# Where a graph network's dense rows are transposed: beside the Gram matrix or between two batch norms

## The edit

Ahead of the diff's details: the Gram products of a dense pair's two groups stand in two places of TensorE's list instead of one, and each is followed by four transposes into the PSUM tile PN. ScalarE copies PN to one of two tiles HC, which reuse the memory of early edge tiles, and SyncE stores HC in `hin_tab` in the turned layout, a slot later than it stored HI. Between the norms a dense pair is loaded straight into HT; only edge pairs are still transposed. HT and ZT have two sets, the first products of pair j stand ahead of the second products of pair j-1, and the loops are unrolled.

```diff
@@ -103,6 +103,10 @@
     def group_rows(table, g):
         return table[bass.ds(g * GR, GR), :].rearrange("(p j) d -> p j d", j=4)
+    def turned_group(g):
+        return hin_tab[g * GR:(g + 1) * GR, :].rearrange("(p j) d -> p (j d)", j=4)
     def edge_rows(table, base, tile, nt):
...
@@ -468,6 +473,8 @@
...
     R2 = two("R2", [P, 4, D])
+    HC = [t[:, :, :].rearrange("p k d -> p (k d)") for t in (runs_w, ef_w4)]
     XDW = [sb(ctx, f"a_XD{k}", [P, 2, 4, D]) for k in range(2)]
...
@@ -545,13 +553,18 @@
...
             def hin_store(s, b):
-                sp.wait_ge(ln2.normed, 2 * s + b + 1)
                 if is_e(s):
+                    sp.wait_ge(ln2.normed, 2 * s + b + 1)
                     i, nt = number(s), SUB[b]
...
                         sp.dma_start(edge_rows(table, base, first_tile(i, b), nt), HI[b][:, 0:nt, 0:D]).then_inc(hin_st[b], 16)
-                else:
-                    sp.dma_start(group_rows(hin_tab, 2 * number(s) + b), HI[b][:, :, 0:D]).then_inc(hin_st[b], 16)
+            def dense_store(s, b):
+                if not is_e(s):
+                    q = 2 * number(s) + b
+                    sp.wait_ge(d_copy, q + 1)
+                    sp.dma_start(turned_group(q), HC[b]).then_inc(hd_st[b], 16)
             def x_load(s, b):
...
@@ -656,6 +669,9 @@
...
                     features(0)
+                if sl.step > 1:
+                    for b in range(2):
+                        dense_store(sl.step - 2, b)
                 for hop, i in sl.its[:1]:
...
@@ -666,14 +682,16 @@
...
                     m_store(IT - 1)
-            for b in range(2):
-                hin_store(NS - 1, b)
+            for s in (NS - 2, NS - 1):
+                for b in range(2):
+                    dense_store(s, b)
             sp.wait_ge(zeroed, 16 * len(padded))
...
                 sp.wait_ge(hin_st[b], hin_need(NS))
+                sp.wait_ge(hd_st[b], 16 * PAIRS)
                 sp.wait_ge(m_x1_st[b], 16 * (IT // 2))
...
@@ -828,13 +846,18 @@
...
-            def gram_dense(s):
-                for b in range(2):
-                    pe.wait_ge(ln2.normed, 2 * s + b + 1)
-                    for k in range(4):
-                        last = nc.tensor.matmul(PG[:, 0:D + 1], HI[b][:, k, 0:D], HI[b][:, k, 0:D + 1], start=False, stop=False,
-                                                skip_group_check=True)
-                    last.then_inc(gr, 1)
+            def gram_dense(s, b):
+                pe.wait_ge(ln2.normed, 2 * s + b + 1)
+                for k in range(4):
+                    nc.tensor.matmul(PG[:, 0:D + 1], HI[b][:, k, 0:D], HI[b][:, k, 0:D + 1], start=False, stop=False,
+                                     skip_group_check=True)
+                q = 2 * number(s) + b
+                pe.wait_ge(*((d_copy, q) if q else (mask_set, 1)))
+                if s >= slots[GAP[1]].step - 1:
+                    pe.wait_ge(free_out, 1)
+                for k in range(4):
+                    last = nc.tensor.transpose(PN[:, k * P:(k + 1) * P], HI[b][:, k, 0:D], ident[:, :])
+                last.then_inc(d_turn, 1)
             def gram_mean(i):
...
@@ -876,6 +899,7 @@
...
                     pe.wait_ge(free_set, 1)
+                    pe.wait_ge(d_copy, 2 * d_before(s - 1))
                     nc.tensor.transpose(PN[0:NT, 0:P], free[:, :], ident[:, :]).then_inc(free_turned, 1)
...
@@ -894,6 +918,8 @@
...
                     hop_prod(hop, i)
+                if s and not is_e(s - 1):
+                    gram_dense(s - 1, 0)
                 for hop, i in sl.its[1:]:
...
@@ -902,10 +928,11 @@
...
                 if s and not is_e(s - 1):
-                    gram_dense(s - 1)
+                    gram_dense(s - 1, 1)
                 for hop, i in sl.its[1:]:
                     hop_prod(hop, i)
-            gram_dense(NS - 1)
+            for b in range(2):
+                gram_dense(NS - 1, b)
             gram_mean(IT - 1)
...
@@ -972,8 +999,14 @@
             def hin(s, b):
                 after(act, hin_st[b], hin_need(s))
-                after(act, gr, 2 * d_before(s) - 1 + b)
+                after(act, d_turn, 2 * d_before(s) - 1 + b)
                 ln2.act_apply(act, s, b, X1[b], HI[b][:, :, 0:D])
+            def hin_turned(s, b):
+                q = 2 * number(s) + b
+                act.wait_ge(d_turn, q + 1)
+                after(act, hd_st[b], 16 * number(s))
+                nc.scalar.activation(HC[b], PN[:, :], AF.Copy).then_inc(d_copy, 1)
             def r1_rows(s, b):
...
@@ -1017,6 +1050,8 @@
...
                     h0(s, b)
+                if s > 1 and not is_e(s - 2):
+                    hin_turned(s - 2, 1)
                 if s:
...
@@ -1035,6 +1070,8 @@
...
                         ln1_apply(s + 1, b)
+                if s and not is_e(s - 1):
+                    hin_turned(s - 1, 0)
                 if k + 1 < len(slots) and slots[k + 1].its and slots[k + 1].its[0] == (hops[0], 0):
...
@@ -1052,8 +1089,11 @@
...
             ln2.act_std(act, NS - 1)
+            hin_turned(NS - 2, 1)
             for b in range(2):
                 hin(NS - 1, b)
+            for b in range(2):
+                hin_turned(NS - 1, b)
...
         def _(dve):
...
@@ -1406,113 +1447,110 @@
...
     HI = [sb(ctx2, f"b_HI{b}", [P, 4, D]) for b in range(2)]
-    HT = [sb(ctx2, f"b_HT{b}", [P, 512]) for b in range(2)]
-    ZT = [[sb(ctx2, f"b_Z{c}{b}", [P, 512]) for b in range(2)] for c in range(2)]
+    HT = [[sb(ctx2, f"b_HT{r}{b}", [P, 512]) for b in range(2)] for r in range(2)]
+    ZT = [[[sb(ctx2, f"b_Z{r}{c}{b}", [P, 512]) for b in range(2)] for c in range(2)] for r in range(2)]
     Y = [sb(ctx2, f"b_Y{b}", [P, 512]) for b in range(2)]
     BP = [ps(ctx2, f"b_BP{b}") for b in range(2)]
-    BQ = [ps(ctx2, f"b_BQ{b}") for b in range(2)]
+    BQ = [[ps(ctx2, f"b_BQ{b}") for b in range(2)], [PG, PB1]]
+    BT = PH
     b_in, b_turn, b_ht, b_p1, b_z, b_p2, b_y, b_rec, b_st = (sems("b_in", 2), sem("b_turn"), sem("b_ht"), sems("b_p1_", 2),
                                                             sems("b_z_", 2), sem("b_p2"), sem("b_y"), sem("b_rec"), sems("b_st", 2))
-    BPAIRS = GROUPS // 2
-    BT, BQ2 = PH, [PG, PB1]
+    t_in = [sems(f"t_in{r}_", 2) for r in range(2)]
+    BPAIRS, BD = GROUPS // 2, DG // 2
+    def b_ready(j, b):
+        return (t_in[j % 2][b], 16 * (j // 2 + 1)) if j < BD else (b_ht, 2 * (j - BD) + b + 1)
     with nc.Block() as block:
...
         def _(sp):
-            def load(j, ends=(False, False)):
-                for b in range(2):
-                    after(sp, b_turn, 2 * j + b - 1)
-                    if ends[b]:
-                        rows = hin_tab[bass.ds((2 * j + b) * GR, GR), :].rearrange("(k p) d -> p k d", p=P)
-                    else:
-                        rows = group_rows(hin_tab, 2 * j + b)
-                    sp.dma_start(HI[b][:, :, :], rows).then_inc(b_in[b], 16)
+            def load(j):
+                for b in range(2):
+                    g = 2 * j + b
+                    if j < BD:
+                        after(sp, b_p1[1], 2 * (j - 2) + b + 1)
+                        sp.dma_start(HT[j % 2][b][:, :], turned_group(g)).then_inc(t_in[j % 2][b], 16)
+                    elif j < BPAIRS:
+                        after(sp, b_turn, 2 * (j - BD - 1) + b + 1)
+                        if g >= DG + RG:
+                            rows = hin_tab[g * GR:(g + 1) * GR, :].rearrange("(k p) d -> p k d", p=P)
+                        else:
+                            rows = group_rows(hin_tab, g)
+                        sp.dma_start(HI[b][:, :, :], rows).then_inc(b_in[b], 16)
             def store(j):
...
                     sp.wait_ge(b_y, 2 * j + b + 1)
-                    sp.dma_start(y2_tab[bass.ds(2 * j + b, 1), :, :].rearrange("o p r -> p (o r)"), Y[b][:, :]).then_inc(b_st[b], 16)
+                    sp.dma_start(y2_tab[2 * j + b:2 * j + b + 1, :, :].rearrange("o p r -> p (o r)"), Y[b][:, :]).then_inc(b_st[b], 16)
             load(0)
             load(1)
-            FIRST = (DG + RG) // 2
-            with sp.Fori(0, FIRST - 2) as j:
+            for j in range(BPAIRS):
                 load(j + 2)
                 store(j)
-            load(FIRST, (False, True))
-            store(FIRST - 2)
-            with sp.Fori(FIRST - 1, BPAIRS - 2) as j:
-                load(j + 2, (True, True))
-                store(j)
-            store(BPAIRS - 2)
-            store(BPAIRS - 1)
             for b in range(2):
...
         def _(pe):
             def turn(j):
-                for b in range(2):
-                    q = 2 * j + b
-                    pe.wait_ge(b_in[b], 16 * (j + 1))
-                    after(pe, b_ht, q - 1)
-                    for k in range(4):
-                        last = nc.tensor.transpose(BT[b][:, k * P:(k + 1) * P], HI[b][:, k, :], ident[:, :])
-                    last.then_inc(b_turn, 1)
-            def it(j, w1, more=True):
+                if BD <= j < BPAIRS:
```

(84 more changed lines are left out.)

## What the kernel has to compute

```python
def _L1_gnn_ref(node_feats, edge_feats, eps, W1, b1, gamma1, beta1, W2, b2, gamma2, beta2, src, dst):
    ...
    h = (1.0 + eps[0]) * node_feats + hv_new
    h = h @ W1 + b1
    h = jax.nn.relu(_batchnorm(h, gamma1, beta1))
    h = h @ W2 + b2
    h = jax.nn.relu(_batchnorm(h, gamma2, beta2))
    return h
...
h = jnp.maximum(_layernorm(x, axis=-1), 0.0)
x = x + _L0_gnn_ref(h, edge_index, edge_weight, ...)
h = jnp.maximum(_layernorm(x, axis=-1), 0.0)
x = x + _L1_gnn_ref(h, edge_attr_128, ...)
```

## Baseline

| | |
|---|---|
| time, three runs | 4079.16, 4080.94, 4090.12 us |
| the profiled execution | 4093.47 us, its span 4091.8 us |
| busy over the span | TensorE 68%, VectorE 55%, ScalarE 49%, GpSimd 35% |
| second stage, 1668 to 2236 us (568 us) | TensorE busy 566.39, VectorE 206.43, ScalarE 297.21 us; granted clock 1.00; DMA 0.39, 134 GB/s |
| first stage, 1100 to 1300 us (200 us) | TensorE busy 120.31, VectorE 140.03, ScalarE 97.98, GpSimd 69.10 us; granted clock 0.75 |

### Its profile

One profiled execution on the slowest core, in us unless ns is written; L12 is line 12 of the kernel. 1 busy time (PEld: TensorE's weight loads), 2 busy tenths in 40 slices (PEclk: granted clock), 3 DMA queues, 4 the chain that ended last, 5 costly groups with the idle time before them and its releaser, 6 DMA issues. The chain is left out here.

```text
span 4091.8 us, 47753 instructions
## 1 busy us (share of the span) xinstructions
PE 2784.2 (68%) x11751; PEld 1778.2 (43%) x11751; DVE 2240.0 (55%) x8541; ACT 2009.2 (49%) x4321; POOL 1433.9 (35%) x1505
## 2 busy tenths in 40 slices
PE   4766544576665656899998344778887877765731
PEld 2443333445444445444544211556555555443521
DVE  5433345566677645233333533877777877674530
ACT  1555545574544544455554644555656554443410
POOL 5454334424333243000000000645454454443365
PEclk8778777788877788899999567888888888776765
DMA  3544423344454444333333744444444444221110
GB/s 81 148 140 132 121 83 106 97 128 127 122 143 134 137 136 127 115 135 136 133 135 118 247 142 149 153 132 137 135 149 137 142 137 136 86 88 62 49 36 33
DMA packets 526769, 499.35 MB, mean 122 GB/s; under 512 B 57504, under 2 KB 389541, under 8 KB 526410
## 3 DMA queue, kind: packets, MB, share of 16 engines
q1 hardware_dynamic: 475038, 409.93, 31.5%
q0 software_dynamic: 47184, 85.73, 7.9%
q10 hardware_dynamic: 4316, 1.13, 0.1%
HBM read 240.91 MB, written 260.14 MB: 122 GB/s over the span
## 5 line engine op out<-in xcount | busy, mean ns | idle before, releaser
L1762 POOL DMA_INDIRECT h_G<-step_tab,row_i x294 | 285.8, 972 | 607.3 <-DMA step_tab<-l_NR 301.3
L285 POOL DMA_INDIRECT h_G<-msg_tab,row_i x294 | 285.6, 972 | 498.3 <-DVE h_M L305 218.2
L806 PE MATMUL a_PA<-a_H,w 128*128 128x512 f32 x504 | 297.0, 723 | 154.0 <-ACT a_H L962 136.8
L1762 POOL DMA_INDIRECT h_M<-step_tab,row_i x294 | 284.3, 967 | 240.4 <-PE h_P L1864 145.3
L219 ACT ACTIVATE l_ln_sd<-l_ln_mv,lneps 128x8 f32<-128x8 f32 (+1 forms) x136 | 40.9, 300 | 537.2 <-DVE l_ln_mv L2081 293.7
L1521 DVE TENSOR_SCALAR b_Y<-b_BP,col 128x512 f32<-128x512 f32 x148 | 109.9, 743 | 354.0 <-PE b_BP L1475 354.0
L1475 PE MATMUL b_BP<-b_Z,w 128*128 128x512 f32 x592 | 266.3, 592 | 0.0
L1181 DVE TENSOR_TENSOR a_X<-a_XR,a_P 128x512 f32<-128x512 f32 x126 | 83.0, 671 | 327.8 <-PE a_P L828 127.3
L2117 DVE TENSOR_TENSOR_SCAN h_T<-keep,h_T,h_P 128x512 f32<-128x512 bf16 x196 | 223.1, 1138 | 46.4 <-issue 14.4
L1503 ACT ACTIVATE b_Z<-b_BQ,bn 128x512 f32<-128x512 f32 x148 | 115.0, 777 | 256.9 <-PE b_BQ L1467 256.7
L2129 DVE SCALAR_TENSOR_TENSOR h_Z<-h_P,inv_cnt,rbh 128x128 f32<-128x128 f32 x588 | 164.1, 342 | 129.3 <-remote 109.9
(11 more groups left out here) (338 smaller groups left out, 6902.4 us busy)
## 6 DMA issues: line engine op xcount, KB each, us to landing
b_HI<-hin_tab SPq DMA_DIRECT2D x148, 256.0 KB, 2.7
y_tab<-b_Y SPq DMA_DIRECT2D x148, 256.0 KB, 2.0
l_Y<-y_tab SPq DMA_DIRECT2D x148, 256.0 KB
l_X<-x_tab SPq DMA_DIRECT2D x148, 256.0 KB
x_tab<-a_X SPq DMA_DIRECT2D x112, 256.0 KB
hin_tab<-a_HI SPq DMA_DIRECT2D x112, 256.0 KB
a_XR<-in_x SPq DMA_DIRECT2D x97, 256.0 KB
out_rows<-l_O SPq DMA_DIRECT2D x97, 256.0 KB
```

Source lines behind the costliest of these rows:

```text
L285: pool.indirect_dma_start(out=G[b][:, j, :], out_offset=None, in_=self.table[:, :], in_offset=bass.IndirectOffsetOnAxis(ap=row_i[:, t + j: ...
L806: nc.tensor.matmul(PA[b][:, 0:nt * P], w[:, :], h[b][:, 0:nt, :].rearrange("p t d -> p (t d)"), start=True, stop=True).then_inc(done, 1)
L1762: pool.indirect_dma_start(out=GR_[i % 2][b][:, k, :], out_offset=None, in_=table[:, :], in_offset=bass.IndirectOffsetOnAxis(ap=row_i[:, t ...
```

## Timing with the edit

Slower: a run takes 1.1% more time than it did.

| | before | changed |
|---|---|---|
| median time of the runs | 4090.71 us (10 runs) | 4130.81 us (9 runs) |
| ratio to before | | 1.0108, 95% interval 1.0079 to 1.0137 |
| span of the profiled execution | 4091.8 us | 4131.7 us |
| first stage, ScalarE's first to last H0 copy | 1565.3 us | 1623.6 us |
| second stage, first product's first weight load to last bias | 573.8 us | 563.7 us |

The changed kernel is about 1.1% slower. The forecast was a gain of about 0.8% (4047 us).

The account below looks back on a forecast made before the run. The prediction took TensorE to bound the second stage (-42 us) and a chain of mutually waiting engines, none full, the first (+13, some +10, -15, about +8 us): net -34 us, 4047 us, range 4020 to 4078 us.

Parts of the forecast that it names:

- A dense pair between the norms gets 0.86 us shorter: Second stage, bound by TensorE: removing eight transposes takes 0.86 us from each of 49 dense pairs, -42 us.
- Running first products a pair ahead leaves every reader time: Second stage: issuing first products one pair earlier makes no reader wait; no cost was charged.
- the 25 edge pairs stay as they are: Second stage: the 25 edge pairs keep their transposes and copies; no change in time was charged.
- The first stage would lose about 8 us: First stage, a chain through engines waiting for each other: +13 and some 10 us, less 15 us, about +8 us.
- 0.6 us in some 21 hop slots: First stage: a ScalarE copy between the normalised rows and the root VectorE waits for, 0.6 us per slot, +13 us.
- some 10 us in other slots: First stage: the added work in the other slots, and the last store, add some 10 us.
- The strongest way to the other side that was named: First stage: copies and as much transpose time enter the chain in all 49 dense slots, about +100 us; slower had 0.09.
- What TensorE would give back, 15 us: First stage: half the Gram products move into TensorE's idle stretch, lightening a slot's second half; may give back 15 us.

## Review

### Why the prediction was wrong

- **A dense pair between the norms gets 0.86 us shorter: right.** The stage was bound by TensorE at a granted clock of 1.00, and a dense pair fell from 7.74 to 6.87 us with TensorE busy all the time. The dense pairs' part of the stage fell from 381.1 to 347.2 us, 34 us and not 42, as the pipeline, a pair longer, has to be filled and left.
- **Running first products a pair ahead leaves every reader time, and the 25 edge pairs stay as they are: wrong.** SyncE issued the next edge load behind the store of a pair (at 2127.23 us, the store at 2125.15 us). That store waits for the pair's second products, which now come a pair later. The transposes then waited for the load, and an edge pair took 8.6 to 9.5 us instead of 7.74 us; the edge part grew from 192.7 to 216.6 us. With only the load put ahead of the store an edge pair took 7.74 us again, and the stage 534.3 us instead of 563.7 us, 39.5 us less than before the change. So the stage gained 10.1 us where 42 us were forecast, and the forecast held nearly once this wait was gone.
- **The first stage would lose about 8 us: wrong, and the step that turned the sign.** It lost 58 us (1565.3 to 1623.6 us). The forecast charged a copy's busy time, 0.6 us in some 21 hop slots where a norm's root stands behind the copy, some 10 us in other slots without a row for it, and took it that TensorE's part would fit into idle time. It left out what the copy waits for. ScalarE reaches the copy of a pair's first group right behind the normalised rows, idles there until TensorE has formed that group's Gram products and transposes, and the root of the hop's layer norm, or in the last hop the hop's own rows, stand behind it. In a slot of the first hop the root came 4.56 us after the start of the normalised rows, and 3.09 us before the change; over the 14 slots the delay adds up to 20.1 us. The first hop lost 20 us, the third 8 us, and the last, for which the forecast had only a share of those 10 us, 26 us.
- **The main cause of the measured slowdown** is the place of this copy in ScalarE's list, together with the place of the edge load behind the store in SyncE's, a wait of about the same size (29 us of the second stage). With the copy moved behind the hop's work, and nothing left out, the first stage took 1599.7 us, 24 to 34 us less than three profiles of the changed stage, the roots of the first hop were late by 0 us, and the ratio to before was 1.0025 instead of 1.0108 and 1.0106. With the Gram products put back as well, the median was 4109.87 us, against 4141.58 us for the changed kernel on the same chip. The Trainium skill, page "PSUM — Partial Sum Buffer", section "Engine vs sequencer instructions", says that ScalarE's and VectorE's queues are strictly first in, first out; the trace agrees for ScalarE: in the slot of the first hop named above the root's moments were ready at 818.66 us (a statistics record of 0.58 us that started at 818.08 us), and the root was taken at 831.01 us, right behind the copy.
- **The strongest way to the other side that was named**, all added copy and transpose time in the chain of every slot (+100 us in the first stage, 4140 us in all), is not what happened. It comes near the measured 4130.81 us by luck, as the first stage lost 58 us and the second gained 10 us and not 42. With copies of one column in the old place the first stage fell by 3 to 13 us only, with three quarters of the transposes left out as well by 14 to 24 us. But these two also shorten ScalarE's stop at the copy (the roots of the first hop were late by 12.3 and 2.2 us), the ratio with short copies (1.0035) is close to that with the copy moved, and the last hop fell as far with short copies (to 193.9 us) as with the copy moved (to 194.1 us). So in the last hop it is not shown how much is the copy's length and how much its place.
- **What TensorE would give back, 15 us, did not appear as a gain.** TensorE's idle stretch ahead of the hop's second turn did shrink, from 7.62 to 5.45 us in the slots looked at, but with the copy already moved, the Gram products put back behind the rows' products gave 1593.1 us against 1599.7 us, less than two profiles of one kernel differ. So it is neither shown that moving them ahead helped nor that it hurt.
- **The sum:** +58 us in the first stage, -34 us for the dense pairs, +24 us for the edge pairs make +48 us; the rest of the execution was 8 us shorter in the profile after. The spans differ by 40 us.
- **Open:** about 28 us of the first stage's loss remain with the copy moved and the products put back (1593.1 against 1565.3 us). How much of them is the added work and how much the gathers' varying landing is not shown. Nor is it settled that the edge load alone lowered the ratio by more (1.0108 to 0.9990, about 48 us) than its trace shows (29 us); that ratio was taken on a chip where the changed kernel was not run, as were those with the copy moved alone and with short copies. The edge load put ahead and the copy moved were not run together.

### What to carry to other kernels

An instruction added to an engine that is half idle costs its wait as well as its busy time: ask what it waits for, and which instruction of a dependent chain stands behind it in the same list, and put it behind that one. When software pipelining delays a result by a step, look through the issuing engine's list for loads that stand behind a store of that result. A transfer that had time to spare can turn into a wait on every step without any more bytes or busy time.

### What the runs showed of the hardware

The same kernel before had medians of 4090.71, 4114.65 and 4097.23 us on three occasions, 0.6% apart, more than half of the effect studied. In three of the profiles (narrow copies, quarter transposes, products put back) the first slot began at 54.0 to 54.9 us instead of 43.9 to 44.5 us; nothing here says why, so lengths between two marks were compared and not ends.
